# Ratio attention: ScalarE's squares of adjacent units taken two at a time

## The edit

ScalarE's five units per chunk were 2, 5, 8, 11 and 14; now they are 2, 3, 8, 9 and 14, so that GpSimd's eleven are 0, 1, 4, 5, 6, 7, 10, 11, 12, 13 and 15. Where both units of a quad are ScalarE's, one instruction over two adjacent slots of `y` (2048 columns) takes both squares. It is issued after both reciprocal square roots of the quad, waits for the second of them, and adds two to the semaphore `sq_act`. Unit 14 keeps an instruction of 1024 columns.

```diff
-ACT_SQ = (2, 5, 8, 11, 14)
+ACT_SQ = (2, 3, 8, 9, 14)
...
                 for u in range(0, UNITS, 2):
                     rsqrt(n, u)
                     rsqrt(n, u + 1)
-                    for q in (u, u + 1):
-                        if q in ACT_SQ:
-                            act.wait_ge(rsqrt_done, n * UNITS + (q + 1 + RS0))
-                            nc.scalar.activation(y[:, q % YRING], y[:, q % YRING], ACT.Square).then_inc(sq_act, 1)
+                    mine = [q for q in (u, u + 1) if q in ACT_SQ]
+                    if mine:
+                        q, r = mine[-1], mine[0] % YRING
+                        act.wait_ge(rsqrt_done, n * UNITS + (q + 1 + RS0))
+                        nc.scalar.activation(y[:, r:r + len(mine)], y[:, r:r + len(mine)], ACT.Square).then_inc(sq_act, len(mine))
```

## The computation

```python
def _L0_attn_ref(x, w_qkv, b_qkv, w_out, b_out):
    ...
    q = jax.nn.elu(q) + 1
    k = jax.nn.elu(k) + 1
    rot_q = apply_rope(q)
    rot_k = apply_rope(k)
    attn_num = jnp.einsum('bhid,bhjd->bhij', rot_q, rot_k)
    attn_denom = jnp.einsum('bhid,bhjd->bhij', q, k)
    attn_weights = attn_num / attn_denom
    out = jnp.einsum('bhij,bhjd->bhid', attn_weights, v)
    ...
```

## Baseline

| what | value |
|---|---|
| median of 3 runs | 5365.74 us (5364.93 to 5366.34) |
| profiled execution, its own time | 5370.8 us |
| its span | 5369.0 us |
| TensorE busy (matmuls) | 4867.9 us, 91% of the span |
| VectorE busy | 4057.0 us, 76% |
| ScalarE busy | 3487.9 us, 65% |
| GpSimd busy | 3051.9 us, 57% |
| mean granted TensorE clock | 0.942 of full speed |

### Its profile

One profiled execution on the slowest core, in us unless ns is written; L12 is line 12 of the kernel. 1 busy time (PEld: TensorE's weight loads), 2 busy tenths in 40 slices (PEclk: granted clock), 3 DMA queues, 4 the chain that ended last, 5 costly groups with the idle time before them and its releaser, 6 DMA issues. The chain is left out here.

```text
span 5369.0 us, 99140 instructions
## 1 busy us (share of the span) xinstructions
PE 4867.9 (91%) x24816; PEld 2009.3 (37%) x24816; DVE 4057.0 (76%) x6006; ACT 3487.9 (65%) x4565; POOL 3051.9 (57%) x1898
## 2 busy tenths in 40 slices
PE   6769999999999999999999997688888988888798
PEld 3313333333333333333333332355554445555443
DVE  4758888888888888888888886677774237777523
ACT  3558888888888888888888884344443224444322
POOL 1368898998988988989989894122121002122100
PEclk9879999999999999999999998888888998888899
DMA  3441122022202110220222002200000000000000
GB/s 102 145 73 19 16 29 29 5 29 29 29 6 29 28 22 13 29 29 6 29 29 29 6 6 99 69 3 3 3 3 17 0 21 3 3 3 3 17 0 31
DMA packets 104982, 140.72 MB, mean 26 GB/s; under 512 B 41900, under 2 KB 78336, under 8 KB 98816
## 3 DMA queue, kind: packets, MB, share of 16 engines
q1 hardware_dynamic: 104960, 140.47, 12.8%
HBM read 94.26 MB, written 46.14 MB: 26 GB/s over the span
## 5 line engine op out<-in xcount | busy, mean ns | idle before, releaser
L648 DVE TENSOR_TENSOR wt<-ps_n,y 128x512 f32<-128x512 f32 x4096 | 2565.9, 684 | 366.5 <-PE ps_n L570 362.0
L524 POOL TENSOR_TENSOR y<-y 128x1024 f32<-128x1024 f32 x1408 | 2640.7, 1893 | 326.7 <-ACT y L610 323.9
L610 ACT ACTIVATE y<-ps_d 128x1024 f32<-128x1024 f32 x2048 | 1982.5, 1020 | 385.2 <-DVE wt L648 215.9
L570 PE MATMUL ps_n<-qr,kr 96*128 x4096 | 1420.2, 382 | 4.9
L542 PE MATMUL ps_d<-qf,kf 96*128 (+1 forms) x4104 | 1224.3, 380 | 0.3 <-ACT y L610 0.3
L549 PE MATMUL ps_o<-wt,v_pair 128*32 128x512 f32 x8200 | 1092.9, 605 | 0.8 <-DVE wt L648 0.8
L570 PEld LDWEIGHTS ps_n<-qr,kr 96*128 x4096 | 335.6, 97 | 1188.9 <-issue 947.5
L619 ACT ACTIVATE y<-y 128x1024 f32<-128x1024 f32 x640 | 677.1, 1058 | 8.2
L942 POOL TENSOR_TENSOR wa_u<-wa_u,wa_vs 128x256 f32<-128x256 f32 x66 | 48.2, 731 | 1053.3 <-DVE wa_vs L1110 1053.3
L542 PEld LDWEIGHTS ps_d<-qf,kf 96*128 (+1 forms) x4104 | 399.2, 97 | 460.5 <-issue 30.6
L1070 ACT ACTIVATE wa_pr<-wa_sm,wa_nmx 128x256 f32<-128x256 f32 x512 | 253.8, 497 | 448.7 <-DVE wa_nmx L1146 448.7
(11 more groups left out here) (142 smaller groups left out, 4309.4 us busy)
## 6 DMA issues: line engine op xcount, KB each, us to landing
qk_part<-p SPq DMA_DIRECT2D x24, 1024.0 KB, 4.5
value_groups<-osb SPq DMA_DIRECT2D x512, 32.0 KB, 1.6
og<-value_groups SPq DMA_DIRECT2D x32, 512.0 KB, 7.4
qf<-qk_part SPq DMA_DIRECT2D x96, 128.0 KB, 4.4
kf<-qk_part SPq DMA_DIRECT2D x96, 128.0 KB, 7.7
qr<-qk_part SPq DMA_DIRECT2D x96, 128.0 KB, 10.9
kr<-qk_part SPq DMA_DIRECT2D x96, 128.0 KB, 14.2
w_qkv_l<-in_L_ffn_wqkv SPq DMA_DIRECT2D x3, 1536.0 KB, 6.9
```

The lines of the kernel that those rows point to most:

```text
L524: nc.gpsimd.tensor_tensor(y[:, r], y[:, r], y[:, r], ALU.mult).then_inc(sq_pool, 1)
L570: nc.tensor.matmul(ps_n[:, tile % NRING, :], kr[:, ds(k_at + tile * P, P)], qr[:, ds(q_at, CH)], start=True, stop=True).then_inc(num_done, 1)
L610: nc.scalar.activation(y[:, u % YRING], ps_d[:, u % 2], ACT.Abs_reciprocal_sqrt).then_inc(rsqrt_done, 1)
L648: nc.vector.tensor_tensor(wt[:, tile % WRING, :], ps_n[:, tile % NRING, :], y[:, u % YRING, tile % 2, :], ALU.mult).then_inc(w_ready, 1)
```

## Timing with the edit

The kernel now needs 0.83% more time.

The median went from 5365.34 to 5409.19 us (5406.32 to 5412.65, 4 runs each): 43.9 us slower, ratio 1.0083, 95% interval 1.0071 to 1.0096. One execution of a kernel further down, the one with a single pair in quad 1, ran in a slow state (8746.65 us at a mean granted clock of 0.775); it is not in that kernel's ratio, and without it the median there is 5371.38 us.

The account below looks back on a forecast made before the run. TensorE was taken to bound the ratio attention, busy 499.2 of 500 us. A stall of 0.35 us in each of 128 chunks gave 45 us more than the 5366 us of no loss: 5410 us, between 5375 and 5445.

Parts of the forecast that it names:

- the direction: Ratio attention as a whole: slower, chance 0.78, against 0.15 within 0.2% and 0.07 faster.
- the mechanism: ScalarE in quad 4: the pair makes quad 5's roots late, so TensorE waits for their slot for its next denominators.
- the size given for the stall: TensorE, waiting for the slot of quad 5's roots: roughly 0.35 us in each of 128 chunks.
- what joining saves: ScalarE: two squares of 1.06 us become one instruction of 1.90 us, saving 0.22 us twice a chunk.
- the delayed roots: ScalarE, quad 5: roots begin near 1517.45 instead of 1516.42 and end near 1519.37; TensorE wants their slot at 1518.97.
- 0.2 us of cover: TensorE's weight load for the next denominators runs under the matmul before, so 0.2 us of lateness is hidden.
- The 45 us forecast for the ordinary quads: Whole kernel: 128 chunks times a TensorE stall of 0.35 us, 45 us slower.
- Quad 1 costs nothing: Quad 1: the same lag meets idle time of TensorE at the turn of the loop and should nearly vanish.
- GpSimd within VectorE's need: GpSimd's eleven squares, 20.7 of 23.0 us, in runs of four: within some tenths of VectorE's need without passing it.
- joining by itself brings nothing: ScalarE: the saving of 0.22 us twice a chunk is on an engine that is not the bound, so brings nothing.

## Review

### Why the prediction came out as it did

The measured time, 5409 us, lies next to the 5410 that were forecast, and the direction and the mechanism are right. But the size given for the stall does not follow from the prediction's own terms, a small loss had no term, and what joining saves was mis-sized.

**The main cause: ScalarE is late for TensorE in one quad of eight.** TensorE forms denominators into two slots, and a slot is free only when ScalarE has taken the reciprocal square root out of it. A quad, one eighth of a chunk, lasts 2.83 us on TensorE. With two squares in quad 4 (units 8 and 9), ScalarE needs 3.85 us from the start of that quad's roots to the start of those of quad 5, and the denominators of quad 6, which need the slots of quad 5, start 0.13 us after each of these late roots ends. That quad then takes 3.15 us, and 0.32 us in each of 128 chunks are 41 of the 43.9 us lost. The cause was shown from both sides: with the same units and the same order of GpSimd, but one square per quad, the kernel took 5363.5 us against 5365.4 before; with everything as before and one unused square more on ScalarE behind that of unit 8, it took 5402.7 us.

**The forecast of the stall: the mechanism right, the closeness of the number luck.** The prediction set the end of the delayed roots, 1519.37, against TensorE's next weight load in the old trace, 1518.97, allowed 0.2 us of cover, and named a stall of roughly 0.35 us; measured are 0.32. Its terms give only 1519.37 - 1518.97 - 0.2 = 0.20 us, 26 us over 128 chunks, and it says nothing of where the other 0.15 comes from. Two errors in them cancelled: the pair began 2.03 us behind the roots, not 1.94, and held ScalarE for 1.82 us, not 1.90. The 45 us forecast for the ordinary quads stand against 41 us there and 4 us in chunks that it did not consider. The term that is lacking is the way from the end of a root to TensorE's start, with which the terms come to 0.33 us: in the trace after, TensorE starts 0.13 us behind the recorded end of the root. That fits what the Trainium skill states in "Perfetto Trace Analysis", section "Per-instruction lifecycle": on ScalarE the recorded span ends when the write is acknowledged, and the semaphore's way to the other engines comes after it.

**Quad 1 costs nothing: right.** The prediction said that the lag of the first pair meets time that TensorE loses anyway at the turn of its loop. With that pair alone in the kernel, the quad at the turn took 3.23 us, as before the change (1528.42 to 1531.65 in its trace; with both pairs too, 1518.06 to 1521.29), and the chunk 23.03 us.

**GpSimd within VectorE's need: right in the ordinary chunk, missed in a few.** VectorE waited for GpSimd's squares twice in the whole run. But the first chunk of each pair of heads has GpSimd also copy values into `v_pair`, behind the square of unit 4. The waits for that copy in the kernel after (us, times):

```profile
who waited for it (us, times):
  PE ps_o L549: 4.0, 8
```

TensorE waited for it in no chunk before the change. One such chunk after (`L524` is GpSimd's square, `L533` its copy):

```profile
702.03 1.92 ACT L610 ACTIVATE y<-ps_d 128x1024 f32<-128x1024 f32 x2
...
703.11 1.89 POOL L524 TENSOR_TENSOR y<-y 128x1024 f32<-128x1024 f32 x1 [1.46 <-ACT y L610]
...
704.95 1.16 POOL L533 COPY v_pair<-v_all 128x256 f32 x2
...
705.47 1.07 PE L549 MATMUL ps_o<-wt,v_pair 128*32 128x512 f32 x8 [0.48 <-POOL v_pair L533]
```

And the same two steps before:

```profile
704.42 1.16 POOL L533 COPY v_pair<-v_all 128x256 f32 x2
...
705.13 1.06 PE L549 MATMUL ps_o<-wt,v_pair 128*32 128x512 f32 x8
```

The root of unit 4, right behind the pair, begins 3.85 us after the roots of quad 1 (3.10 before), so GpSimd's square and copy come late: the copy begins 0.52 us ahead of the product that needs the first 0.40 us of it, where it was 0.71, and the product waits. In seven of these chunks the loss is 0.90 us instead of 0.32, so 0.58 more, 4 us in all, which the prediction had no term for; the eighth wait is in the first chunk of the stage. With quad 1's pair alone, too, these seven took 0.58 us more. With one square per quad they took nothing more, and with an unused square behind that of unit 8, which leaves quad 1 as it was, 0.03.

**What joining saves: mis-sized.** The prediction put the saving at 0.22 us a pair, from the durations of the instructions. By ScalarE's busy time over the whole run it is 0.13, and against two adjacent squares it is 0.08: those hold the engine 1.90 us, since neighbours overlap, and the joined one 1.82 (1504.95 to 1506.77). The Trainium skill states in "ScalarE: Activation LUTs", section "What ACT_TABLE_LOAD costs", a fixed 186 ns for an instruction with immediate scale and bias, and an overlap of about 93 ns between neighbours; the estimate from that page is 93 ns saved for one instruction less, and the 80 ns of the trace come near it. The prediction also said that joining by itself brings nothing. Against two singles on the same units it loses: the joined square waits for the second root of its quad and begins 2.03 us behind the first, where a single square of the first unit begins at 1.82. With two singles the kernel took 5397.6 us, 12 us less than with the joined instruction. So of the 43.9 us some 32 come from placing two squares in one quad, and 12 from joining them.

### What to carry to other kernels

An engine with spare time on average can still set the pace if the order of its work is uneven: compare the work of each stretch between two deadlines (here 3.85 us against a quad's 2.83, in a chunk where it was busy 20 of 23 us), not the busy share. Before merging two instructions, subtract the overlap that neighbours have already from what the merge saves, and add the wait for the later of its inputs. A pause that the bounding engine has anyway can hide a late neighbour, so the same lag may cost all or nothing by where it falls.

### What the hardware showed beyond what was expected

Two squares of 1024 columns, 1057 ns each on average by their own records, hold ScalarE only 1.90 us when one follows the other, so a sum of recorded durations overstates what one instruction less will save.
